# Attention without picks by TensorE, and node layers, normalizations and weight loads in fewer scopes

## The chip, the cores and the metric

The kernel runs on one core of a Trainium2 chip. The metric is the device time of the whole program in microseconds (us). The core has five engines that matter here: TensorE (PE, with its weight loads as PEld), VectorE (DVE), ScalarE (ACT), GpSimd (POOL) and SyncE (SP), each with its own instruction queue. They meet only through semaphores.

## What is computed

A graph has N = 3125 nodes with D = 128 features and E = 100000 edges, sorted by their target `dst`. Four graph networks are applied in turn, each as a residual step with a layer norm over the features:

```python
x = layernorm(x + L0(x))   # three times: h = x + sum of neighbours; relu(h@W1+b1)@W2+b2; batch norm
x = layernorm(x + L1(x))   # three GATv2 layers, 4 heads of 32
x = layernorm(x + L2(x))   # hypergraph: nodes -> 625 hyperedges -> nodes
x = layernorm(x + L3(x))   # messages silu([x_src, x_dst, w] @ mW1 + mb1) @ mW2, summed by dst; update network
```

One GATv2 layer is the part that this case turns on:

```python
xl, xr = h @ Wl + bl, h @ Wr + br                  # per node, 4 heads x 32
e      = leaky_relu(xl[dst] + xr[src], 0.2)        # per edge
logit  = einsum('ehc,hc->eh', e, att)
alpha  = softmax of logit over the edges of one dst
h_new  = segment_sum(alpha * xr[src], dst) + bias  # then layer norm, gelu, h + h_new
```

## The kernel before

**Tiling.** Nodes stand in 25 windows of P = 125 partitions. Edges stand in 800 tiles of 125, four tiles are a quad (200 quads). A step works on one quad for one window; there are 224 steps (a quad that reaches into two windows is worked on twice), in 14 blocks of 16. `program` calls the stages in order: `prepare`, `layer0`, `prepare_runs`, `layer1`, `layer2`, `layer3`. Every helper opens a `Scope`; at a scope's end all engines meet, and idle time that ends there is shown as ended by PEq L119.

**One attention** (`attention`, L650, called three times by `layer1`). `attention_rows` has written the rows of `xr` with four more columns (132 floats, 528 bytes) to `row_table` in DRAM. Each engine then runs its own list:

- GpSimd (`gather_quads`, L558) fetches the rows of the sources: one indirect DMA for each tile (L567), into a ring of RING = 20 quads. Before each quad it waits until SyncE has counted that place free (`kept`).
- SyncE (`pass_quads`, L571) frees a quad once the step that used it last is weighed (L579 waits for that), 18 quads behind, and tells TensorE when a quad's rows have landed (`here`).
- TensorE spreads the targets' rows over the edges with a one-hot (L854, three bf16 parts), adds the gathered rows (L857), and a block later sums the weighted rows per node (L868).
- VectorE makes the logits (L999, L1003, L1006), the softmax of a block (L1028 to L1082), weighs the rows (L1014, `rows` by `tail`, both in SBUF) and adds sums to `acc` (L1022).
- ScalarE widens one-hots (L741) and loads them.

In the first block VectorE only makes logits, then softmax; from the second block on, step k's logits and step k - 16's weighing alternate. After the last softmax a block of weighing remains.

**Picks.** PICK = 4: of every fourth quad the last tile, 50 tiles of 800, is not gathered. ScalarE loads the sources of several such tiles, spread over all partitions, and lays them in PSUM; VectorE compares them with node numbers (`point`, L968) in three cuts of 9, 8 and 8 windows, which gives 25 one-hots in `hot_n`; TensorE multiplies each with its window of `xr` (`pick`, L876) and sums up the 25 products; ScalarE takes the result out of PSUM and stores it to `picked_rows` in DRAM (`store_picked`, L757), and SyncE fetches it from there into the ring (`fetch`). The first two picked tiles come before the first step, and four follow in each block; the last two blocks have none. `hot_n` lies in the space of the features `ft`, so `attention_rows` first saves `ft` to DRAM (L2465) and SyncE copies it back at the end of `attention` (L722). `message_sums` in `layer3` has picks of its own (every second quad).

**Between the attentions.** A node layer of `layer0` is a scope for the first product (`linear_features`, L264, Relu by ScalarE), one for the second, one for batch norm (VectorE), and one that turns features back to nodes (`to_nodes`, L212). `normalize` (L274) and `normalize_to_features` (L335) compute statistics per window (25 `bn_stats`), 25 aggregations (L304), a root (ScalarE), a reciprocal, and 25 scalings (L315), all but the root on VectorE. Weights are loaded by `load` (L155, a scope of its own, L164) where a layer begins; the pair counts for hyperedges are loaded inside `sums_to_hyperedges`, by SyncE, and first used at L1993.

Of the kernel before, what the change touches and what calls it, by code (L numbers as in the profile page):

```python
# [14 lines left out]
N = 3125  # L15
# [151 lines left out]

def move_nodes(nc, dst, src):
# [105 lines left out]
def normalize(nc, y, eps, before=None, gain=None, shift=None, func=None, after=None, store=None):  # L274


    with Scope(nc) as sc:
        stats = sc.sb("stats", [P, WIN, 6])
        moments = sc.sb("moments", [P, WIN, 2])
        std = sc.sb("std", [P, WIN])  # L280
        rstd = sc.sb("rstd", [P, WIN])
        names = ("step", "stats_ready", "moments_ready", "std_ready", "centered", "scaled", "activated")
        step, stats_ready, moments_ready, std_ready, centered, scaled, activated = (sc.sem(x) for x in names)
        stored = sc.sem("stored")
        block = sc.block()

        if store is not None:
            @block.sync
            def _(sp):
                for w in range(0, WIN, FIVE):  # L290
                    sp.wait_ge(scaled, w + FIVE)
                    wide(sp, store[:, w:w + FIVE, :], y[:, w:w + FIVE, :], stored)
                sp.wait_ge(stored, 16 * len(PIECES) * (WIN // FIVE))

        @block.vector
        def _(dve):
# [3 lines left out]
            for w in range(WIN):  # L300
                dve.bn_stats(stats[:, w, :], y[:, w, :]).then_inc(stats_ready, 1)  # L301
            dve.wait_ge(stats_ready, WIN)
            for w in range(WIN):
                dve.bn_aggr(moments[:, w, :], stats[:, w, :]).then_inc(moments_ready, 1)  # L304
            dve.wait_ge(moments_ready, WIN)
            dve.wait_ge(std_ready, 1)  # L306
            link(dve.reciprocal(rstd[:, :], std[:, :]))  # L307
            if gain is not None:
                for w in range(WIN):
                    dve.scalar_tensor_tensor(out=y[:, w, :], in0=y[:, w, :], scalar=moments[:, w, 0:1], in1=gain,  # L310
                                             op0=ALU.subtract, op1=ALU.mult).then_inc(centered, 1)
                dve.wait_ge(centered, WIN)
            for w in range(WIN):
                if gain is None:
                    dve.tensor_scalar(y[:, w, :], y[:, w, :], moments[:, w, 0:1], rstd[:, w:w + 1], ALU.subtract, ALU.mult).then_inc(scaled, 1)  # L315
                else:
                    dve.scalar_tensor_tensor(out=y[:, w, :], in0=y[:, w, :], scalar=rstd[:, w:w + 1], in1=shift,
                                             op0=ALU.mult, op1=ALU.add).then_inc(scaled, 1)
            dve.wait_ge(scaled, WIN)
            if func is not None:  # L320
                dve.wait_ge(activated, WIN // FIVE)
            if after:
                after(dve, link)

        @block.scalar
        def _(act):
            act.wait_ge(moments_ready, WIN)
            act.activation(std[:, :], moments[:, :, 1], ACT.Sqrt, bias=eps[0:P, :]).then_inc(std_ready, 1)  # L328
            if func is not None:
                for w in range(0, WIN, FIVE):  # L330
                    act.wait_ge(scaled, w + FIVE)
                    act.activation(y[:, w:w + FIVE, :], y[:, w:w + FIVE, :], func).then_inc(activated, 1)


def normalize_to_features(nc, g, y, gain, shift, func, dst, onto=False):  # L335

    with Scope(nc) as sc:
        stats = sc.sb("stats", [P, WIN, 6])
        moments = sc.sb("moments", [P, WIN, 2])
        std = sc.sb("std", [P, WIN])  # L340
        rstd = sc.sb("rstd", [P, WIN])
        grown = sc.sb("grown", [D, N]) if onto else dst
        bank = sc.ps("bank", [128, GROUPS, 512])
        names = ("step", "stats_ready", "moments_ready", "std_ready", "scaled", "turned", "activated")
        step, stats_ready, moments_ready, std_ready, scaled, turned, activated = (sc.sem(x) for x in names)
        block = sc.block()
        part = lambda q: slice(4 * q * P, 4 * q * P + span(q))

        @block.vector
        def _(dve):  # L350
# [6 lines left out]
            for w in range(WIN):  # L357
                dve.bn_stats(stats[:, w, :], y[:, w, :]).then_inc(stats_ready, 1)
            dve.wait_ge(stats_ready, WIN)
            for w in range(WIN):  # L360
                dve.bn_aggr(moments[:, w, :], stats[:, w, :]).then_inc(moments_ready, 1)
            dve.wait_ge(moments_ready, WIN)
            dve.wait_ge(std_ready, 1)
            link(dve.reciprocal(rstd[:, :], std[:, :]))
            for q in range(GROUPS):
                for w in windows(q):
                    dve.tensor_scalar(y[:, w, :], y[:, w, :], moments[:, w, 0:1], rstd[:, w:w + 1], ALU.subtract, ALU.mult).then_inc(scaled, 1)
# [7 lines left out]
        def _(pe):  # L375
            for q in range(GROUPS):
                pe.wait_ge(scaled, windows(q)[-1] + 1)
# [2514 lines left out]
```

## Time and profile before

| | us |
|---|---|
| median of 3 runs (6266.87 to 6272.21) | 6271.84 |
| the profiled execution's own time | 6260.92 |
| its span in the trace | 6259.1 |
| PE / DVE / POOL / ACT busy | 4801.3 / 4168.9 / 3669.9 / 1521.6 |

The profile shows one execution. The three attentions lie at 1081 to 2253, 2359 to 3530 and 3638 to 4809 us, and `message_sums` from about 5130 to 6190 us. A slice in the page's 40 slices is 156.5 us. "Idle before" of a group names what ended the wait of the engine just before it; "issue" is time in which the profile shows nothing that the engine waited for.

### The profile page before, as it was taken

What the parts mean: (1) busy time and instruction counts of PE and PEld (TensorE: products, weight loads), DVE (VectorE), ACT (ScalarE), POOL (GpSimd) and SP (SyncE); (2) the same over time, 40 slices, a digit from 0 to 9 for tenths busy, and PEclk for the clock granted to TensorE, in tenths of its full rate; (3) what the DMA queues carried; (4) which work ended last, traced back from release to release, by engine and by line L of the source; (5) the groups of instructions that cost most, each with busy time, mean ns of one, the idle gap of its engine ahead of it and who ended that gap; (6) DMA issues with size and microseconds to landing.
All of it is one profiled execution on the core that took longest, in us unless ns stands there. A gap on an engine that the chain in (4) does not pass through costs nothing. (4 is left out here: it accounts for less than half of the span.)

```text
span 6259.1 us, 144041 instructions
## 1 busy us (share of the span) xinstructions
PE 4801.3 (77%) x38223; PEld 4209.8 (67%) x38224; DVE 4168.9 (67%) x8933; ACT 1521.6 (24%) x3777; POOL 3669.9 (59%) x3022
## 2 busy tenths in 40 slices
PE   7878884788888756888887568888886349988874
PEld 5764443677787756778877458777875338877764
DVE  8989115777777667777776577777775657656544
ACT  4765001011111120111111101111111104444443
POOL 0000000787787836878878457878785017777774
PEclk9998996899999978999999879999998679999987
DMA  6863441333333323333333233333333124444442
GB/s 163 220 186 125 127 126 33 81 98 100 99 99 98 100 80 80 99 98 102 103 99 101 80 76 100 100 99 100 98 100 93 30 56 117 121 113 114 113 109 67
DMA packets 697472, 642.34 MB, mean 103 GB/s; under 512 B 247063, under 2 KB 637612, under 8 KB 696540
## 3 DMA queue, kind: packets, MB, share of 16 engines
q0 software_dynamic: 240480, 224.74, 15.5%
q10 hardware_dynamic: 283209, 250.20, 13.5%
q1 hardware_dynamic: 173619, 165.34, 9.9%
q8 instruction: 87, 1.43, 0.1%
q14 instruction: 77, 0.63, 0.0%
HBM read 530.33 MB, written 106.38 MB: 102 GB/s over the span
## 5 line engine op out<-in xcount | busy, mean ns | idle before, releaser
L567 POOL DMA_INDIRECT rows<-row_table,now x2250 | 2788.9, 1239 | 1594.6 <-issue 1515.3
L567 POOL DMA_INDIRECT rows<-node_table,now x700 | 848.0, 1211 | 534.0 <-issue 527.9
L868 PE MATMUL sums<-both,hot 125*125 125x137 f32 x5376 | 798.1, 294 | 167.4 <-DVE both L1014 124.8
L868 PEld LDWEIGHTS sums<-both,hot 125*125 125x125 f32 x5376 | 758.3, 198 | 249.2 <-issue 190.0
L999 DVE SCALAR_TENSOR_TENSOR z<-zp,own 125x512 f32<-125x512 f32 x672 | 463.8, 690 | 649.4 <-PE zp L857 644.6
L857 PE MATMUL zp<-rows,ident 125*125 x2700 | 777.0, 412 | 59.1 <-SPq L592 58.2
L854 PE MATMUL zp<-parts,hot_t 125*125 x8100 | 627.5, 228 | 233.6 <-issue 180.1
L876 PE MATMUL turn<-xr,ft 125*125 125x132 f32 x5700 | 747.9, 289 | 70.0 <-DVE ft L968 68.7
L876 PEld LDWEIGHTS turn<-xr,ft 125*125 125x125 f32 x5700 | 724.2, 201 | 75.1 <-DVE ft L968 71.0
L854 PEld LDWEIGHTS zp<-parts,hot_t 125*125 125x125 bf16 x8100 | 587.1, 140 | 271.0 <-issue 268.9
L741 ACT CAST hot<-hot 125x500 f32<-125x500 bf16 x672 | 408.7, 608 | 1449.7 <-PE sums L868 766.0
L968 DVE TENSOR_TENSOR ft<-turn,nodes 125x1000 f32<-125x1000 f32 (+1 forms) x450 | 559.4, 1244 | 97.0 <-ACT turn L751 49.6
L857 PEld LDWEIGHTS zp<-rows,ident 125*125 125x125 f32 x2700 | 468.6, 194 | 116.0 <-issue 64.3
L1313 PE MATMUL mixture<-row_parts,at 125*125 125x384 bf16 x2500 | 465.8, 340 | 88.1 <-DVE at L1370 87.8
L1014 DVE TENSOR_TENSOR both<-rows,xl 125x512 f32 (+1 forms) x672 | 461.1, 687 | 93.2 <-PE sums L868 87.5
L1003 DVE TENSOR_REDUCE both<-z 125x16 f32<-125x512 f32 x672 | 456.8, 680 | 1.6
L1313 PEld LDWEIGHTS mixture<-row_parts,at 125*125 125x125 bf16 x2500 | 339.2, 142 | 163.5 <-issue 55.6
L1407 DVE TENSOR_TENSOR pb<-zp,rows 125x512 f32<-125x512 f32 x224 | 154.5, 690 | 417.2 <-SPq L592 382.9
L1370 DVE TENSOR_TENSOR at<-spread_srcs,nodes 125x1625 bf16<-125x1625 f32 x200 | 356.0, 1781 | 21.4 <-PE mixture L1313 15.1
L1649 DVE TENSOR_SCALAR hot<-nodes,both 125x522 bf16<-125x522 f16 x896 | 315.4, 416 | 20.6 <-PE bank L1688 20.2
L1688 PE MATMUL bank<-hot,hot_dst 125*125 125x261 bf16 x1792 | 262.3, 291 | 68.7 <-DVE hot L1649 43.3
L1303 PE MATMUL zp<-own_parts,hot_t 128*125 x2688 | 218.8, 233 | 116.8 <-DVE pb L1407 108.1
(466 smaller groups left out, 5851.5 us busy)
## 6 DMA issues: line engine op xcount, KB each, us to landing
hot_t<-hots_t ACTq DMA_DIRECT2D x902, 122.1 KB
hot<-hots ACTq DMA_DIRECT2D x896, 122.1 KB
counts<-pairs SPq DMA_DIRECT2D x55, 685.1 KB
rows<-row_table,now POOLq DMA_INDIRECT x2250, 3.5
spread_slots<-slot_table POOLq DMA_DIRECT2D x56, 488.3 KB
hots_t<-hot_t SPq DMA_DIRECT2D x112, 218.8 KB
hots<-hot_dst SPq DMA_DIRECT2D x112, 218.8 KB
pairs<-cells SPq DMA_DIRECT2D x25, 685.1 KB
```

Source lines behind the costliest of these rows:

```text
L567: pool.indirect_dma_start(rows[:, q, j, :], None, table, bass.IndirectOffsetOnAxis(ap=now[:, n, lane + j:lane + j + 1], axis=0)).then_inc( ...
L741: act.copy(hot32[:, q % 2, :], hot[:, q, :]).then_inc(made, 1)
L854: pe.matmul(zp[:, p, j, 0:ROW], hot_t[:, q, j * P:(j + 1) * P], own[part], start=part == 0 and j % 2 == 0, stop=False, skip_group_check=True)
L857: ins = pe.matmul(zp[:, p, 2 * half:2 * half + 2, 0:ROW], g.ident[0:P, 0:P], rows[:, bass.ds(at, 1), 2 * half:2 * half + 2, :].rearrange(" ...
L868: ins = pe.matmul(sums[:, p, 0:ACCW], hot32[:, p, j * P:(j + 1) * P], values[:, p, j, :], start=j == 0, stop=j == HALF - 1)
L876: ins = pe.matmul(bank, hot_n[:, w, :], xr[:, w, :], start=w == 0, stop=w == WIN - 1)
L968: dve.tensor_tensor(hot_n[:, lo:hi, :], src, each(nodes[:, lo:hi], P), ALU.is_equal).then_inc(noded, 1)
L999: dve.scalar_tensor_tensor(out=z[:, p, :, :], in0=zp[:, p, :, 0:D], scalar=0.0, in1=rows_of(own_att, HALF), op0=ALU.max, op1=ALU.mult).the ...
L1003: dve.tensor_reduce(bent[:, p, :, :], z[:, p, :, :].rearrange("p j (h c) -> p j h c", h=HEADS), AX_X, ALU.add).then_inc(reduced, 1)
L1014: dve.tensor_tensor(values[:, q % 2, :, 0:D].rearrange("p j (h c) -> p j h c", h=HEADS), rows[:, bass.ds(at, 1), :, 0:D].rearrange("p a j ...
L1313: ins = pe.matmul(mixture[:, p, 0:3 * D], hot_n[:, w, :], row_parts[:, w, :, :].rearrange("p k f -> p (k f)"), start=w == 0, stop=w == WIN ...
L1370: dve.tensor_tensor(hot_n[:, lo:hi, :], src, each(nodes[:, lo:hi], P), ALU.is_equal).then_inc(noded, 1)
```

## The change

Two parts.

*Attention.* The picks go: `gather_quads` gets no list of picked quads, so all 800 tiles of an attention are gathered, and the comparisons, the products, the loads of sources, and the store and fetch of picked rows are taken out of every engine's list. `ft` is no longer saved and copied back. `message_sums` keeps its picks.

```diff
         def _(pool):
-            gather_quads(pool, table, rows, now, held_up, staged, kept, rows_in, PICKED)
+            gather_quads(pool, table, rows, now, held_up, staged, kept, rows_in)
...
-            pass_quads(sp, g, now, staged, rows_in, here, kept, weighted, HELD, PICKED, 2, fetch, fetched, fetching)
-            sp.wait_ge(mixed, len(CUTS) * (PICKS + 1))
-            sp.dma_start(ft[:, :], g.features).then_inc(returned, 16)
-            sp.wait_ge(returned, 16)
+            pass_quads(sp, g, now, staged, rows_in, here, kept, weighted, HELD)
...
-            def pick(t, r, bank=mixture):
-                pe.wait_ge(noded, len(CUTS) * t + r + 1)
-                if r == 0 and not (isinstance(t, int) and t == 0):
-                    pe.wait_ge(evicted, t)
-                for w in range(*CUTS[r]):
-                    ins = pe.matmul(bank, hot_n[:, w, :], xr[:, w, :], start=w == 0, stop=w == WIN - 1)
-                ins.then_inc(mixed, 1)
...
-                dve.tensor_tensor(hot_n[:, lo:hi, :], src, each(nodes[:, lo:hi], P), ALU.is_equal).then_inc(noded, 1)
...
         def _(sp):
-            sp.dma_start(g.features, ft[:, :]).then_inc(moved, 16)
```

*Scopes.* A class `Moments` takes the place of the 25 aggregations by a few instructions over all 25 windows. `normalize` scales 15 windows on VectorE and 10 on ScalarE, stores in pieces as they come, and lets SyncE load weights for the next layer (`loads`); `normalize_to_features` gives ScalarE every fourth window. `node_layer` is one scope for two products, batch norm and the turn to nodes; the third adds into `x` as it evicts. The loads of layer 1's weights move to the start of `prepare_runs` on SyncE, those of layers 2 and 3 into the `normalize` of the layer before; the counts for hyperedges are loaded at the start of `layer2`; three rows of the edge weight's vector move into `layer3_rows`.

```diff
+class Moments:
+    def vector(self, dve, link, y):
+        even, odd = (self.stats[:, :, 3 * n:3 * n + 3] for n in range(2))
+        mean, half, var = (t[:, :].unsqueeze(2) for t in (self.mean, self.half, self.var))
+        for w in range(WIN):
+            dve.bn_stats(self.stats[:, w, :], y[:, w, :]).then_inc(self.stats_ready, 1)
+        dve.wait_ge(self.stats_ready, WIN)
+        dve.tensor_tensor(half, even[:, :, 1:2], odd[:, :, 1:2], ALU.subtract).then_inc(self.joined, 1)
+        dve.tensor_tensor(var, even[:, :, 2:3], odd[:, :, 2:3], ALU.add).then_inc(self.joined, 1)
+        dve.tensor_tensor(mean, even[:, :, 1:2], odd[:, :, 1:2], ALU.add).then_inc(self.joined, 1)
+        dve.wait_ge(self.joined, 3)
+        link(dve.scalar_tensor_tensor(out=half, in0=half, scalar=0.25, in1=half, op0=ALU.mult, op1=ALU.mult))
+        dve.scalar_tensor_tensor(out=var, in0=var, scalar=1.0 / D, in1=half, op0=ALU.mult, op1=ALU.add).then_inc(self.var_ready, 1)
+        link(dve.tensor_scalar(self.mean[:, :], self.mean[:, :], 0.5, None, ALU.mult))
+        dve.wait_ge(self.std_ready, 1)
+        link(dve.reciprocal(self.rstd[:, :], self.std[:, :]))
+        link(dve.scalar_tensor_tensor(out=self.off[:, :], in0=self.mean[:, :], scalar=-1.0, in1=self.rstd[:, :], op0=ALU.mult, op1=ALU.mult))
...
 def normalize(...):
+            moments.vector(dve, link, y)
+            dve.sem_inc(ranged, 1)
+            for w in range(near):
+                moments.by_vector(dve, y, w).then_inc(scaled, 1)
...
+            for w in range(near, WIN):
+                moments.by_scalar(act, y, w).then_inc(scaled_too, 1)
...
 def normalize_to_features(...):
             for q in range(GROUPS):
+                for w in far(q):
+                    moments.by_scalar(act, y, w).then_inc(scaled_too, 1)
+                if q > 0:
+                    act.wait_ge(turned, q)
+                    act.activation(grown[:, part(q - 1)], bank[:, q - 1, 0:span(q - 1)], func, bias=shift, scale=gain).then_inc(activated, 1)
...
+def node_layer(nc, g, ft, ht, w1, w2, cols, dst, onto=False):
+        def _(pe):
+            for q in range(GROUPS + 1):
+                if q < GROUPS:
+                    if q >= 4:
+                        pe.wait_ge(active, q - 3)
+                    pe.matmul(bank[:, 2 * q % 8, 0:span(q)], w1, ft[:, part(q)], start=True, stop=True).then_inc(first, 1)
+                if q > 0:
+                    pe.wait_ge(active, q)
+                    if q > 4:
+                        pe.wait_ge(biased, q - 4)
+                    pe.matmul(bank[:, (2 * q - 1) % 8, 0:span(q - 1)], w2, ht[:, part(q - 1)], start=True, stop=True).then_inc(second, 1)
+            pe.wait_ge(biased, GROUPS)
...
+            for q in near:
+                dve.tensor_scalar(ht[:, part(q)], ft[:, part(q)], gain[:, :], back[:, :], ALU.mult, ALU.subtract).then_inc(scaled, 1)
+            for q in evicts[0]:
+                dve.wait_ge(turned, q + 1)
+                if onto:
+                    evict(lambda rows, got: dve.tensor_tensor(rows, got, rows, ALU.add), q)
...
         def _(sp):
+            fetch_all(sp, loads, loaded)
             sp.wait_ge(taken, 1)
```

## Rows read from the trace of the kernel before

**Rows 1.** The page's 40 slices: busy tenths of TensorE and GpSimd.
```profile
PE   7878884788888756888887568888886349988874
POOL 0000000787787836878878457878785017777774
```
**Rows 2.** Groups by line: GpSimd in the first attention; over the span, from the page.
```profile
L567 POOL DMA_INDIRECT rows<-row_table,now x750 | 929.6, 1239 | 897.7 <-issue 870.3 <-SPq L579 27.4
...
L567 POOL DMA_INDIRECT rows<-node_table,now x700 | 848.0, 1211 | 534.0 <-issue 527.9
```
**Rows 3.** Timeline of GpSimd: start, us, engine, line, operation, tiles, [idle before].
```profile
1081.41 1.28 POOL L567 DMA_INDIRECT rows<-row_table,now  x1 [655.72 <-issue]
...
1208.02 1.21 POOL L567 DMA_INDIRECT rows<-row_table,now  x1 [10.52 <-SPq L579]
...
2251.78 1.21 POOL L567 DMA_INDIRECT rows<-row_table,now  x1 [0.30 <-issue]
...
5129.89 1.21 POOL L567 DMA_INDIRECT rows<-node_table,now  x1 [320.77 <-issue]
```
**Rows 4.** Groups by line and shape, whole span, three layers.
```profile
L999 DVE SCALAR_TENSOR_TENSOR z<-zp,own 125x512 f32<-125x512 f32 x672 | 463.8, 690 | 649.4 <-PE zp L857 644.6 <-DVE acc L1073 2.0 <-issue 0.4
...
L968 DVE TENSOR_TENSOR ft<-turn,nodes 125x1000 f32<-125x1000 f32 x300 | 360.0, 1201 | 4.0 <-PE turn L876 4.0
...
L968 DVE TENSOR_TENSOR ft<-turn,nodes 125x1125 f32<-125x1125 f32 x150 | 199.7, 1331 | 93.0 <-ACT turn L751 49.6 <-issue 27.9 <-PE turn L876 12.7
...
L876 PE MATMUL turn<-xr,ft 125*125 125x132 f32 x5700 | 747.9, 289 | 70.0 <-DVE ft L968 68.7 <-ACT both L757 1.3
...
L876 PE MATMUL sums<-xr,ft 125*125 125x132 f32 x1800 | 233.7, 290 | 12.3 <-DVE acc L1022 12.3
```
**Rows 5.** Windows: us, PE, PEld, DVE, ACT, POOL busy, granted clock, DMA share, GB/s.
```profile
1081.40:2253.00 1171.60, 953.44 (x7942) 886.75 (x7943) 827.89 (x1755) 183.02 (x504) 929.62 (x750) 0.94 0.38 97
2070.00:2250.00 180.00, 132.90 (x1033) 119.44 (x1031) 108.74 (x264) 29.10 (x80) 144.30 (x118) 0.89 0.38 101
```
**Rows 6.** Timeline of the first and of the third node layer.
```profile
652.06 7.04 PE L264 MATMUL bank<-ft,w 128*128 128x500 f32 x14 [9.45 <-PEq L119]
...
660.15 5.49 PE L264 MATMUL bank<-ht,w 128*128 128x500 f32 x14 [1.05 <-PEq L119]
...
675.58 4.68 PE L212 MATMUL bank<-ident,ht 128*125 128x128 f32 x25 [9.94 <-PEq L119]
...
681.43 0.27 DVE L1918 MEMSET zero<- 125x256 uint32 x1 [6.37 <-PEq L119]
...
943.10 8.29 PE L264 MATMUL bank<-ft,w 128*128 128x500 f32 x14 [5.70 <-PEq L119]
...
974.14 3.49 DVE L2448 TENSOR_TENSOR x<-x,cur 125x3200 f32<-125x3200 f32 x1 [6.80 <-PEq L119]
```
**Rows 7.** Timeline of layer 0's normalization.
```profile
982.63 1.76 DVE L304 BATCH_NORM_AGGREGATE moments<-stats 125x2 f32<-125x6 f32 x25
...
985.21 6.50 DVE L315 TENSOR_SCALAR x<-x,moments,rstd 125x128 f32<-125x128 f32 x25
```
**Rows 8.** Timeline where layers 1, 2 and 3 begin, and at the hyperedges' counts.
```profile
1028.48 0.61 DVE L2385 COPY whole_down<-edge 4x896 f32<-4x896 f32 x1
...
1038.14 4.20 PE L191 MATMUL bank<-ident,x 125*128 125x125 f32 x25 [17.82 <-PEq L119]
...
4935.69 0.29 SPq L164 DMA_DIRECT2D hw<-n_L_gnn_hyperedge_weight  x1
...
4955.07 0.88 SPq L152 DMA_DIRECT2D counts<-pairs  x2
...
4975.95 3.55 PE L1993 MATMUL turn<-ident,counts 125*125 125x125 bf16 x25 [19.31 <-DMA counts<-pairs]
...
5090.90 0.41 SPq L164 DMA_DIRECT2D m<-in_L_gnn_mW  x1
...
5101.64 5.07 PE L191 MATMUL bank<-ident,x 125*128 125x125 f32 x25 [36.87 <-PEq L119]
```

More of the change, by code:

```diff
@@ new lines, in normalize, with _ @@
+def normalize(nc, y, eps, before=None, store=None, loads=()):
+    near = 3 * FIVE
+    with Scope(nc) as sc:
+        moments = Moments(sc)
+        names = ("step", "ranged", "scaled", "scaled_too")
+        step, ranged, scaled, scaled_too = (sc.sem(x) for x in names)
+        stored, loaded = sc.sem("stored"), sc.sem("loaded")
+        block = sc.block()
+        @block.sync
+        def _(sp):
+            fetch_all(sp, loads, loaded)
+            if store is not None:
+                for n, w in enumerate((0, near, FIVE, near + FIVE, 2 * FIVE)):
+                    if w < near:
+                        sp.wait_ge(scaled, w + FIVE)
+                    else:
+                        sp.wait_ge(scaled_too, w - near + FIVE)
@@ L299, in _ @@
                 before(dve, link)
[L300 to L321, printed above, removed]
@@ L322, in _ @@
-            if after:
-                after(dve, link)
+            moments.vector(dve, link, y)
+            dve.sem_inc(ranged, 1)
+            for w in range(near):
+                moments.by_vector(dve, y, w).then_inc(scaled, 1)
+            dve.wait_ge(scaled, near)
         @block.scalar
         def _(act):
[L327 to L332, printed above, removed]
+            moments.scalar(act, eps)
@@ L355, in add_on @@
                 dve.tensor_tensor(dst[:, part(q)], dst[:, part(q)], grown[:, part(q)], ALU.add)
[L357 to L364, printed above, removed]
+            moments.vector(dve, link, y)
+            dve.sem_inc(ranged, 1)
             for q in range(GROUPS):
-                for w in windows(q):
-                    dve.tensor_scalar(y[:, w, :], y[:, w, :], moments[:, w, 0:1], rstd[:, w:w + 1], ALU.subtract, ALU.mult).then_inc(scaled, 1)
+                for w in near(q):
+                    moments.by_vector(dve, y, w).then_inc(scaled, 1)
                 if onto and q >= 2:
@@ L376, in _ @@
             for q in range(GROUPS):
-                pe.wait_ge(scaled, windows(q)[-1] + 1)
+                pe.wait_ge(scaled, sum(len(near(r)) for r in range(q + 1)))
+                if far(q):
+                    pe.wait_ge(scaled_too, sum(len(far(r)) for r in range(q + 1)))
                 for w in windows(q):
@@ L887, in softmax @@
                 ins.then_inc(turned, 1)
-                if late_pick is not None:
-                    hold(pe, accd, after(BSTEPS * b - 1), held_up_too)
-                    pick(late_pick, 0, late)
                 hold(pe, ends_ready, b + 1, held_up_too)
@@ L2805, in _ @@
         def _(sp):
+            for k in range(3):
+                sp.dma_start(pb[P + k:P + k + 1, :, :], edge_row).then_inc(loaded, 16)
             sp.wait_ge(stored, 1)
```

446 lines of the change are left out of this document (196 added, 250 removed).

## Prediction, made before the result was known

> **What bounds the kernel now.** I read the slices of the page first, to see which stretches look alike; then the groups by line, for what fills them; then the timeline of single engines where one stretch gives way to the next. In the slices GpSimd is busy in four long blocks, three of them one attention each, and TensorE is busy there too, so that either could set the pace [rows 1]. The groups decide it. In one attention GpSimd issues 750 indirect gathers of 1.239 us; its idle time there holds only 27.4 us that end on SyncE, and the rest is a fixed step between two gathers [rows 2]. In message_sums, 700 gathers of the same kind take 1.211 us each, and (534.0 - 320.8)/699 = 0.305 us of idle lies between two of them [rows 2, 3]: a bare cycle of 1.516 us. From the first gather of the first attention to its last pass 2251.78 - 1081.41 = 1170.4 us, 749 cycles [rows 3]. Of these 749 x 1.516 = 1135.5 are bare, 750 x (1.239 - 1.211) = 21.0 are gathers slowed by something, and 13.9 are waits for a free place in the ring, 10.5 of them one wait at the 76th gather [rows 3]. So GpSimd is never long without work: an attention lasts as long as its list of gathers. VectorE waits for TensorE (644.6 us over the three layers), TensorE is busy 953.4 of 1171.6 us, and both keep up [rows 4, 5]. Between the blocks the work goes from engine to engine with little overlap; there a removed step is worth its whole length.
>
> **Part one, attention.** Removed per layer: 50 rows of one-hots that choose one tile in 16, that is 150 VectorE comparisons, 50 x 25 products, and the DMAs that carry sources in and picked rows out and back. Over the layers that is 360.0 + 199.7 us of VectorE and 747.9 + 233.7 us of TensorE [rows 4]. All of it lies beside the gathers and is worth nothing on the path. Added: the 50 tiles are gathered, 800 gathers a layer in place of 750. They stand on the engine that sets the pace, at 50 x 1.516 = 75.8 us a layer.
>
> What comes back: the 10.5 us wait. Gather 76 waits until the first tiles are weighed, after the whole first block and its softmax. The first block loses its one-hots at the start (six comparisons of 1.2 to 1.3 us, 7.5 us of VectorE, before the own rows are cut [rows 4], and twelve more beside the steps) and GpSimd reaches the 21st quad only after 80 gathers, 5 x 1.516 = 7.6 us later than after 75. Both together exceed 10.5, and the later waits of 0.5 to 2.8 us had their cause in the work that goes. I take all 13.9 back. Kept at either end: 0 and 13.9.
>
> The 21.0 us of slowed gathers are not shown apart by a row. They can stay, go, or grow with the gathers to 22.4. Message_sums also builds one-hots on VectorE from PSUM and its gathers stay at 1.211 [rows 2], so I put the slowing on the steps that stay and keep 21.0. The Trainium skill, "SBUF — State Buffer", section "Who interferes with whom", says that a VectorE instruction with two SBUF inputs contends with a GpSimd one that reads SBUF, and one with a single SBUF input, outside the two-port modes, does not; the one-hots have one operand in PSUM, the weighing by `rows` and `xl` (L1014) has two in SBUF, and it stays. By that rule the sum is the one here; were the one-hots the cause, it would be 63 us less, which is the second rival.
>
> So a layer grows by 75.8 - 13.9 = 61.9 us and three by 186. Bounds: 3 x 50 x 1170.4/749 = 234 if waits and slowing keep their share; 3 x (75.8 - 34.9) = 123 if both vanish. On the queues SP loses two fetches for each picked quad and ACT two stores, and the 1.6 MB copy of `ft` out before each attention and back at its end goes; the copy back is issued while the last steps run. I count 0; the bound is 0 to 3 us gained. After the last gather the remaining steps are what they were, since the last two blocks have no one-hots now either.
>
> **Part two, the scopes.** *Node layers (3).* Now two products, the statistics and the turn to nodes are four scopes: 652.06 to 681.43, 29.4 us; the third, from 943.10 to the end of the addition at 977.63, takes 34.5 [rows 6]. Fused, the second product follows the first bank by bank, so ScalarE's and VectorE's passes lie beside TensorE. Left are TensorE's 7.04 + 5.49, an estimated 2.4 for the moments' chain of small instructions (for scale, root and reciprocal in a normalization take 985.21 - 984.39 = 0.82 [rows 7]), 0.4 for the first scaled piece, 4.68 for the turn and 0.6 for the last eviction: 20.6. The third has 8.29 for 7.04 and adds into x in the eviction: 22.4. With 29.4 taken for the second too, the saving is 8.8 + 8.8 + 12.1 = 30. The added waits stand in TensorE's queue (each second product behind ScalarE's Relu of its bank, with the next first product queued behind it); at one bank a turn they could eat half: bounds 15 and 40, where 40 is TensorE's work alone.
>
> *Normalizations (4).* From the aggregation to the end of the scaling pass 9.1 us [rows 7]. The 25 aggregations (1.76) become some six small instructions, about 1.0; of the 25 scalings 15 stay on VectorE, 15/25 x 6.50 = 3.9, and ten go to ScalarE beside them. With root, reciprocal and the new offset: 6.0, a saving of 3.1. In the last one SP's stores come piece by piece and hide part of it: 1.8. Sum 11, bounds 4 and 17. *Normalizing into features (4).* The same moments, but ScalarE already follows TensorE there, so the windows given to it stand before its Gelu or Silu in one queue: 3.5 gained, bounds -4 and 16.
>
> *Weights.* Layer 1's ten loads now fill 1029.09 to 1038.14 [rows 8]; moved to the start of prepare_runs on SP, ahead of its four stores, they have 37 us of VectorE work above them, from 991.7 to 1029.1 [rows 7, 8]: 9.0 - 0.6 = 8.4. Layer 3's 10.7 us [rows 8] go under layer 2's last normalization, and its three edge rows to SP in layer3_rows, ahead of a store that waits for the first product anyway: 10.6. Uncovered, each would cost its old length. Layer 2's four loads go the same way, and its counts, issued at 4955.07 and first used at 4975.95, are issued where those loads stand now, at 4935.69 [rows 8]. They have the SP queue to themselves, so TensorE starts at 4935.8 + 20.9 = 4956.7: 19.3, loads included. What may be late next there is VectorE's cutting of y, which I allow 5 us: bounds 14 and 19. Weights in all: 38, bounds 30 and 39.
>
> **Sum.** 30 + 11 + 3.5 + 38 = 83 given back (bounds 45 and 112), 186 taken: +103. Against the profiled execution (6260.9 us, span 6259.1) that is 6364; the median of the runs shown lies 10.9 us above that execution, so the median becomes 6271.8 + 103 = 6375.
>
> **Rivals.**
> 1. Waits and slowed gathers keep their share. For it: VectorE's step (L1014) and the rows' landing would now keep step with each other, and the block's softmax still holds up the ring. Against: the waits' cause goes. +234 - 83 = +151: 6423.
> 2. The slowing goes with the one-hots: each gather 1.211. For it: VectorE is freed of 187 us a layer. Against: message_sums has one-hots and none of it. +123 - 83 = +40: 6312.
> 3. TensorE's clock. Its work in a layer falls to 953.4 - (747.9 + 233.7)/3 = 626 us, and with more idle time the granted clock may fall: it is 0.94 over the attention and 0.89 from 2070 us on, the end without one-hots, which holds gathers as closely [rows 5]. At the lower of the levels 1.2 and 2.4 GHz throughout, 626 x 0.94/0.5 = 1177 us, with the present 218 us of idle 1395 in place of 1232: +489 beyond the forecast, 6864. Below 0.75 or so TensorE would begin to decide; nothing in rows 5 is near it.
> 4. The other side: the scopes give back what the gathers take. The place is the stretch outside the four blocks, the mechanism overlap across the removed barriers; it decides from 186 - 13 = 173 us on, or from 110 if rival 2's gathers hold too. Against: my upper bound for all scopes is 112, so it takes both ends at once: 123 - 112 = +11, 6283, no change.
> 5. The scopes don't do what they say: fused layers run in turn and loads are still waited for, 25 us given back. +161: 6433.
>
> **Chances.** Forecast 63% (its own range 6340 to 6405), rival 1 15%, rival 2 10%, rival 3 3%, rival 4 4%, rival 5 5%. A measurement of this kernel tells some 0.2% (12.5 us) from no change. Only rival 4 lies inside that or below: slower 96%, within 3%, faster 1%. The range 6318 to 6430 holds the forecast, rival 1 and the near side of 2 and 5.
>
> **What would show it.** GpSimd: 800 gathers from first to last in about 1232 us, mean near 1.237, hardly a wait on SyncE; 1211 or 1250 speaks for rivals 2 or 1. No `ft<-turn` comparisons, TensorE busy near 626 of 1232 us, granted clock above 0.75. Node layers near 21 and 22 us from first product to the next scope; no idle of 9 and 11 us ahead of the two turns of x; TensorE's wait for counts down to a few us. The prediction is wrong if gathers come closer than 1.51 us, if GpSimd waits for TensorE, or if the scopes give back under 45 or over 112.

## The result, and the profile after

The changed kernel takes 6377.26 us in the median of 8 runs (6368.88 to 6388.02), against 6271.47 us before: 1.0173 times, 95% interval 1.0161 to 1.0185. The forecast was 6375. The profiled execution took 6382.19 us, span 6380.5. That is 121 us above the profiled execution of before, while the medians differ by 106: executions of one kernel lie up to 20 us apart, so a stage is compared between traces, and a total between medians.

The page's slices of the changed kernel, TensorE, GpSimd and the granted clock:

```profile
PE   7879884666766655666766646666666368988875
...
POOL 0000003888888828888888548888888007777774
PEclk9999996787877776877777767877887678999986
```

A slice is now 159.5 us. Against [rows 1] the first attention's block on GpSimd begins one slice earlier, the blocks are fuller (mostly 8, where 7 and 8 took turns), and TensorE is emptier and slower in them. GpSimd's group in the first attention, then the page's group of message_sums:

```profile
L593 POOL DMA_INDIRECT rows<-row_table,now x800 | 993.4, 1242 | 858.5 <-issue 846.0 <-SPq L605 12.5
...
L593 POOL DMA_INDIRECT rows<-node_table,now x700 | 848.0, 1211 | 502.5 <-issue 497.4
```

GpSimd's timeline: the first gather, the 81st (the first that needs a used place of the ring) and the last.

```profile
1040.84 1.46 POOL L593 DMA_INDIRECT rows<-row_table,now  x1 [614.97 <-issue]
...
1165.35 1.21 POOL L593 DMA_INDIRECT rows<-row_table,now  x1 [0.31 <-issue]
...
2276.53 1.21 POOL L593 DMA_INDIRECT rows<-row_table,now  x1 [0.30 <-issue]
```

From first to last gather the three attentions take 1235.7, 1231.1 and 1228.5 us, where [rows 3] gave 1170.4 (1169.4 and 1169.7 in the other two): 185.9 us more. No idle of GpSimd in them is longer than 0.54 us: the 10.5 us wait of [rows 3] is gone. The clock and the busy times of the first attention (columns as in [rows 5]):

```profile
1040.80:2278.00 1237.20, 801.67 (x5462) 706.94 (x5462) 646.93 (x1607) 163.94 (x443) 993.35 (x800) 0.79 0.33 88
```

Outside the attentions the trace gives back 64.5 us: 40.6 before the first gather (1040.84 for 1081.41), 31.4 between the third attention and message_sums, while the two stretches between attentions grew by 3.6 and 2.5 and the tail by 1.4. The timeline of the first and third node layer and of the normalization after it:

```profile
648.83 3.45 PE L2326 MATMUL bank<-ft,w 128*128 128x500 f32 x4 [9.38 <-PEq L119]
...
661.11 0.72 DVE L2362 TENSOR_SCALAR ft<-bank,cols 128x500 f32<-128x500 f32 x1
...
662.58 0.86 DVE L2365 BATCH_NORM_STATS2 stats<-ft 128x6 f32<-128x500 f32 x2
...
665.90 4.47 PE L2339 MATMUL bank<-ident,ht 128*125 128x128 f32 x25 [4.79 <-DVE ht L2376]
...
671.26 0.27 DVE L1795 MEMSET zero<- 125x256 uint32 x1 [0.51 <-PEq L119]
...
924.65 3.67 PE L2326 MATMUL bank<-ft,w 128*128 128x500 f32 x4 [5.96 <-PEq L119]
...
944.96 2.85 DVE L2380 TENSOR_TENSOR x<-bank,x 125x512 f32<-125x512 f32 x5 [0.16 <-PE bank L2339]
...
953.37 0.20 DVE L296 TENSOR_TENSOR half<-stats 125x25 f32<-125x25 f32 x1
...
955.39 3.93 DVE L312 TENSOR_SCALAR x<-x,mean,rstd 125x128 f32<-125x128 f32 x15 [0.15 <-DVE off L305]
```

The rows that answer to [rows 8], where layers 1, 2 and 3 begin:

```profile
996.12 0.61 DVE L2258 COPY whole_down<-edge 4x896 f32<-4x896 f32 x1
...
997.26 4.23 PE L199 MATMUL bank<-ident,x 125*128 125x125 f32 x25 [9.30 <-PEq L119]
...
5083.64 0.84 SPq L152 DMA_DIRECT2D counts<-pairs  x2
...
5096.54 0.45 PE L2634 MATMUL turn<-ident,w 128*128 128x128 f32 x1 [40.74 <-PEq L119]
...
5106.21 3.58 PE L1865 MATMUL turn<-ident,counts 125*125 125x125 bf16 x25 [2.73 <-DVEq L1767]
...
5217.39 3.94 DVE L312 TENSOR_SCALAR x<-x,mean,rstd 125x128 f32<-125x128 f32 x15
...
5221.87 4.76 PE L199 MATMUL bank<-ident,x 125*128 125x125 f32 x25 [23.05 <-PEq L119]
```

### The profile page after: what moved, and what is told of

It reads as the page before. It is cut to its first block and busy times, and to the rows that moved or that the text cites. A ratio compares the mean times of both kernels' runs of the same rounds, so it can differ in the third digit from the quotient of the medians.

```text
span 6380.5 us, 124935 instructions
## 1 busy us (share of the span) xinstructions
PE 4357.0 (68%) x30723; PEld 3684.2 (58%) x30724; DVE 3623.0 (57%) x8316; ACT 1473.7 (23%) x3625; POOL 3849.3 (60%) x3172
## 3 DMA queue, kind: packets, MB, share of 16 engines
q10 hardware_dynamic: 254649, 235.22, 12.3%
## 5 line engine op out<-in xcount | busy, mean ns | idle before, releaser
L593 POOL DMA_INDIRECT rows<-row_table,now x2400 | 2968.1, 1237 | 1566.7 <-issue 1533.7
L812 PE MATMUL zp<-rows,ident 125*125 x2700 | 978.9, 496 | 545.6 <-SPq L618 542.6
L899 DVE SCALAR_TENSOR_TENSOR z<-zp,own 125x512 f32<-125x512 f32 x672 | 465.0, 692 | 1370.0 <-PE zp L812 1341.8
L823 PEld LDWEIGHTS sums<-both,hot 125*125 125x125 f32 x5376 | 887.8, 227 | 163.3 <-issue 82.7
L809 PE MATMUL zp<-parts,hot_t 125*125 x8100 | 731.5, 250 | 354.3 <-DVE both L906 243.4
L823 PE MATMUL sums<-both,hot 125*125 125x137 f32 x5376 | 915.5, 323 | 57.9 <-ACT hot L750 30.2
L812 PEld LDWEIGHTS zp<-rows,ident 125*125 125x125 f32 x2700 | 572.6, 236 | 659.5 <-issue 578.5
L809 PEld LDWEIGHTS zp<-parts,hot_t 125*125 125x125 bf16 x8100 | 697.1, 161 | 405.0 <-issue 400.2
L903 DVE TENSOR_REDUCE both<-z 125x16 f32<-125x512 f32 x672 | 456.7, 680 | 1.6
L1092 ACT ACTIVATE onehot<-hot,ew 125x125 f32<-125x125 bf16 x896 | 283.3, 387 | 77.2 <-issue 50.9
L1180 PEld LDWEIGHTS zp<-own_parts,hot_t 128*125 128x125 bf16 x2688 | 203.1, 145 | 134.5 <-issue 134.0
L918 DVE TENSOR_TENSOR acc<-acc,sums 125x137 f32 x672 | 194.6, 290 | 138.8 <-PE sums L823 103.6
```

Of the source, the lines that this page charges most:

```text
L593: pool.indirect_dma_start(rows[:, q, j, :], None, table, bass.IndirectOffsetOnAxis(ap=now[:, n, lane + j:lane + j + 1], axis=0)).then_inc( ...
L809: pe.matmul(zp[:, p, j, 0:ROW], hot_t[:, q, j * P:(j + 1) * P], own[part], start=part == 0 and j % 2 == 0, stop=False, skip_group_check=True)
L812: ins = pe.matmul(zp[:, p, 2 * half:2 * half + 2, 0:ROW], g.ident[0:P, 0:P], rows[:, bass.ds(at, 1), 2 * half:2 * half + 2, :].rearrange(" ...
L823: ins = pe.matmul(sums[:, p, 0:ACCW], hot32[:, p, j * P:(j + 1) * P], values[:, p, j, :], start=j == 0, stop=j == HALF - 1)
L899: dve.scalar_tensor_tensor(out=z[:, p, :, :], in0=zp[:, p, :, 0:D], scalar=0.0, in1=rows_of(own_att, HALF), op0=ALU.max, op1=ALU.mult).the ...
L903: dve.tensor_reduce(bent[:, p, :, :], z[:, p, :, :].rearrange("p j (h c) -> p j h c", h=HEADS), AX_X, ALU.add).then_inc(reduced, 1)
```

## The experiments

**1. The second part alone: scopes_only.** The changed kernel with `attention` and `attention_rows` of before.

```diff
-            gather_quads(pool, table, rows, now, held_up, staged, kept, rows_in)
+            gather_quads(pool, table, rows, now, held_up, staged, kept, rows_in, PICKED)
...
+            sp.dma_start(g.features, ft[:, :]).then_inc(moved, 16)
```

> The second part alone: the changed kernel with the attention of before (picks, 750 gathers, ft saved and copied back). Theory: the two parts add up and the scopes' gain does not hang on the attention; the medians give 186 - 106 = 80 us for it, so about 6191 us, ratio to before 0.987, each attention 1170 us from first gather to last. Rival 1: the lower TensorE clock of the pickless attention ate part of the scopes' gain (the profile of the changed kernel shows 64.5, not 80); at the clock of before the scopes then give 85 to 95 us: 6176 to 6186. Rival 2: the scopes give under 45 us and the attention costs less than read from the gathers: above 6226 us.

Measured: 6200.04 us against 6272.20, ratio 0.9893 (0.9878 to 0.9908), which is 67 us less (58 to 77) and 13 short of the 80 expected. Its stretches outside the attentions (and outside message_sums, which keeps its length) give 1617.8 us against 1689.7 before, 71.9 less; its attentions are 10 us longer than before in sum: their waits for the ring grew from 39.1 to 46.8 us and their slowed gathers by 2.3; why the waits grew is not shown. The two stretches between attentions, from the last gather to the next first one, stand at 107.7 and 107.9 us, as before (107.4 and 109.7), where the changed kernel has 111.0 and 112.2. Over all traces the six stretches with picks have 107.4 to 109.7 us, mean 108.2, and the eighteen without 106.8 to 114.2, mean 111.3: what grew there came with the attention, not with the scopes, but not in every execution. Rival 2 falls. The 85 to 95 us of rival 1 aren't there either; only those few us at the ends are.

**2. The first part alone: picks_out_only.** The kernel before with `attention`, `attention_rows` and `pass_quads` of the changed one (the diff above, turned round).

> The first part alone: the kernel before with the attention of the changed kernel (800 gathers, no picks, ft not saved). Theory: 50 more gathers a layer at 1.516 us less the 13 us of ring waits, 3 x 62 = 186 us, and 6 to 10 us more at the ends of the attentions, where TensorE runs at the lower clock: 6457 to 6468 us, ratio 1.030 to 1.031. Rival 1: waits and slow gathers keep their share: +234, 6505 us. Rival 2: the parts do not add up: with 6191 for the other part alone this one would be away from 6457 by more than 15 us.

Measured: 6459.47 us, ratio 1.0294 (1.0280 to 1.0308), 184 us more (176 to 193); attentions of 1234.8, 1230.2 and 1230.7 us, 112.1 and 114.1 between them. The parts add up: 0.9893 x 1.0294 = 1.0184, inside the interval of both together, if only just. Both rivals fall.

**3. The slowed gathers: weigh_psum.** The changed kernel; the weighing reads the weights where TensorE's transposes left them.

```diff
-                                  tail[:, bass.ds(HALF * AHEAD * i + HALF * q, HALF), 0:HEADS].unsqueeze(3)...
+                                  turn[0:P, 0, 0:HEADS * BT].rearrange("p (h s) -> p s h", h=HEADS)[:, bass.ds(HALF * AHEAD * i + HALF * q, HALF), :].unsqueeze(3)...
```

> The changed kernel, with the weighing on VectorE (rows by weights) reading the weights where TensorE left them in PSUM, and not their copy in SBUF; so it has one SBUF input in place of two. Theory: the slowed gathers (72 to 83 a layer over 1.3 us, 19 to 26 us a layer) are those that start under this instruction; they go, all gathers take 1.211 us, an attention is 799 x 1.516 = 1211 us in place of 1229 to 1236: 55 to 70 us less, 6307 to 6322 us, ratio to before 1.006 to 1.008. Rival 1: the slowing comes from something else in the attention (the weight copies, ScalarE's casts, the reduce of 512 elements): 6377 us as before this edit, ratio 1.017. Rival 2: any VectorE write in SBUF slows a gather's start: half of it stays, 6345 us.

Measured: 6331.37 us, ratio 1.0098 (1.0082 to 1.0113) where the changed kernel has 1.0173: some 47 us less, short of the 55 to 70 expected. GpSimd in the first attention, and the weighing by form:

```profile
L593 POOL DMA_INDIRECT rows<-row_table,now x800 | 971.6, 1214 | 861.4 <-issue 845.8 <-SPq L605 15.5
```
```profile
L910 DVE TENSOR_TENSOR both<-rows,turn 125x512 f32 x504 | 342.9, 680 | 72.0 <-PE sums L823 66.2 <-issue 5.7
```

The weighing takes as long as before (680 ns, 686 in the changed kernel), but the mean gather falls from 1242 to 1214 ns and the attentions to 1214.1, 1213.0 and 1212.8 us, 55.5 less in sum. For each gather one can look which VectorE instruction was running when it began. In the changed kernel, of 2400 gathers in the three attentions 273 began under the weighing, and 174 of them took over 1.3 us; the other 43 of the 217 that took so long began under other instructions with two SBUF inputs or under a cast. With the weights in PSUM 289 began under the weighing, and none took over 1.3 us; 32 such gathers are left in all, under other instructions with two SBUF inputs (24) and that cast (8, of 17 that began under it). Of 535 gathers that began there under the two long instructions with one SBUF input (L899, L903) none was slow. So it is the second SBUF input, not VectorE's being busy.

How long a gather takes follows from when it begins. A weighing and a gather of the changed kernel that begins under it:

```profile
1160.25 0.69 DVE L910 TENSOR_TENSOR both<-rows,xl 125x512 f32<-125x512 f32 x1 [0.32 <-issue]
1160.48 1.54 POOL L593 DMA_INDIRECT rows<-row_table,now  x1 [0.30 <-issue]
```

The gather ends 1.08 us after the weighing does, and so do 201 of the 273 (1.08 to 1.10): they lose what is left of the weighing but 0.13 us. The 50 that began in its last 0.13 us lost nothing. Of the 22 that began in its first 0.05 us eight took 1.72 us; the other 14 lost nothing, and there the weighing took 0.72 to 0.77 us in place of 0.69. So the one that comes second waits. This is what the Trainium skill, "SBUF — State Buffer", section "Who interferes with whom", says of a VectorE instruction with two SBUF inputs beside a GpSimd one that reads SBUF: an exclusive lock on the shared port pair. The trace agrees for the gather, by the numbers above. It differs the other way round: a weighing is not held for a gather's 1.21 us, for the 421 that began 0.2 to 1.2 us into one took 0.69 us at most.

**4. TensorE's load and clock: busy_pe.**

```diff
+                    if q:
+                        for w in range(*CUTS[q - 1]):
+                            pe.matmul(turn[0:P, 1, 0:ROW], g.ident[0:P, 0:P], xr[:, w, :], start=w == 0, stop=w == WIN - 1)
                     spread_rows(k + 1, GROUP * b + i + (q + 1) // AHEAD, (q + 1) % AHEAD, places[q])
```

> The changed kernel with 25 more products of the picks' shape for each four steps of blocks 2 to 14 on TensorE (identity by a window of xr, into a PSUM bank that nobody reads); no comparison, no DMA and no wait is added. It puts back the load that the picks had on TensorE, alone. Theory: the gathers set the pace, so the attention stays at 1229 to 1236 us; the granted clock in it goes back from 0.80 to about 0.95, and the 3.6 and 2.5 us by which the two stretches between attentions grew shrink to 0 to 1; in all 0 to 12 us less than the changed kernel, 6365 to 6377 us. Rival 1: TensorE's load was what made the gathers wait for the ring before: 10 us a layer come back, 6400 to 6410 us. Rival 2: the low clock costs more than the ends show: under 6360 us.

Measured: 6391.39 us, ratio 1.0192 (1.0178 to 1.0206), not told apart from the changed kernel's 1.0173, and over the 6365 to 6377 us expected. Its first attention:

```profile
1044.10:2281.00 1236.90, 974.15 (x8017) 906.18 (x8018) 645.61 (x1602) 163.24 (x441) 993.06 (x800) 0.88 0.34 88
```

TensorE is as busy as with the picks, its clock 0.88 for 0.79 (0.95 was expected), and the attentions stay at 1235.4, 1229.9 and 1233.3 us: neither load nor clock sets their pace, and rival 1 falls. In the first attention the last softmax begins 10.4 us after the last gather, where it is 11.9 in the changed kernel and 9.0 before; but the added products stand between the last steps too, and the stretches between attentions did not shrink (112.0 and 112.6), which I had expected. So it gives back only part of what is lost at the ends, and isn't a clean test of the clock there.

**5. The changed kernel again: after_again.**

> The changed kernel as it is, once more, beside the others: 6377 us, ratio to before 1.016 to 1.0185; its profile tells how much of the 64.5 us given back outside the attentions in the first profile is the execution's own: 60 to 80 us.

Measured: 6386.56 us, ratio 1.0175 (1.0161 to 1.0189). Its stretches outside the attentions sum to 1635.2 us, the first profile's to 1625.2, before 1689.7: the give-back net of all losses is 55 to 65 us by traces, at and under the lower end of what was expected.

**6. The ring's margin: ring19.**

```diff
-    sp.sem_inc(kept, RING)
+    sp.sem_inc(kept, credit)
...
-            pass_quads(sp, g, now, staged, rows_in, here, kept, weighted, HELD)
+            pass_quads(sp, g, now, staged, rows_in, here, kept, weighted, HELD, credit=RING - 1)
```

> The changed kernel with one place less counted free at the start of an attention (19 quads of 20). Theory: the ring's first wait went by a narrow margin: in the changed kernel the first quad is weighed 119.4 us after the first gather and its place is free 2.3 us later, at 121.7, and the 81st gather is asked for at 121.9 to 122.3; with 19 places the 77th gather is asked for 4 x 1.53 = 6 us earlier, so a wait of 4 to 6 us a layer comes back at gather 77 and at few others: 12 to 20 us in all, 6389 to 6397 us. Rival: the shorter first block alone is worth the 10.5 us, and the wait stays away: 6377 us.

Measured: 6445.77 us, ratio 1.0268 (1.0252 to 1.0283), 58 us above the changed kernel. GpSimd at the 77th gather, 121.2 us after the first (1054.14), and its group in the first attention:

```profile
1175.31 1.21 POOL L593 DMA_INDIRECT rows<-row_table,now  x1 [3.23 <-SPq L605]
```
```profile
L593 POOL DMA_INDIRECT rows<-row_table,now x800 | 989.2, 1237 | 884.7 <-issue 848.5 <-SPq L605 36.2
```

The wait came back where it was expected, so the margin there is narrow; it is 3.2 to 4.0 us in the three attentions, a little under the 4 to 6 expected. The gather begins 0.95 us after the first weighing ends (120.2 us after the first gather), not 2.3, and in the changed kernel the 81st is asked for at 123.3 to 124.2 us, not 121.9 to 122.3: there the margin is 2 to 3 us. But it is narrow in later blocks too: gathers 305, 361 and 589 wait 4.9, 4.2 and 6.5 us, and an attention loses 20 us, three to five times what I expected. The changed kernel runs free of ring waits by less than the time of one quad, in several places.

**7. VectorE alone in normalize_to_features: ntf_vector.**

```diff
-        near = lambda q: windows(q)[0:3]
-        far = lambda q: windows(q)[3:]
+        near = lambda q: windows(q)
+        far = lambda q: windows(q)[4:]
```

> The changed kernel with all windows of the normalization into features scaled by VectorE again, the moments as in the changed kernel. Theory: ScalarE's shares of 0.48 us stand in its queue before each Gelu and set the pace where nothing is added on; from the first instruction of the moments to the next scope 11.36 us becomes 10.3 to 10.7 in the first attention's and in the update's (before: 10.98), and in the two that add on 12.29 becomes 13.0 to 13.6 (before: 13.78). In all no change that the median shows. Rival: the moments' chain is what is slow, and 11.36 stays.

Measured, in one execution: 10.42 and 10.46 us where nothing is added on (11.41 and 11.38 in the changed kernel), as expected; 14.57 and 14.54 us in the two that add on, a miss on the slow side (12.29 and 12.26; before 13.78 and 13.75). Its ScalarE in the third:

```profile
5037.98 1.28 ACT L412 ACT_TABLE_LOAD   x1 [3.15 <-PE bank L400]
5039.27 2.09 ACT L412 ACTIVATE grown<-bank,norm 128x500 f32<-128x500 f32 x3
```

The load of Gelu's table stands behind the wait for TensorE when ScalarE has no share before it; with a share it is loaded earlier, beside VectorE (2.9 us after the first instruction of the moments in the changed kernel, 4.4 here). So ScalarE's shares cost 1 us in two of the four places and give 2.3 in the others, part of it by chance of where the table is loaded.

**8. Two terms taken away: old_node_layers and late_counts.** `layer0` of the kernel before in the changed kernel; and the counts loaded inside `sums_to_hyperedges` again.

```diff
-            @block.sync
-            def _(sp):
-                wide(sp, counts[:, :, :], pairs[0:low, :, :].rearrange("w p n -> p w n"), counts_in)
...
 def sums_to_hyperedges(...)
+        @block.sync
+        def _(sp):
+            wide(sp, counts[:, :, :], pairs[0:low, :, :].rearrange("w p n -> p w n"), counts_in)
```

> The changed kernel with the node layers of the kernel before (two products, batch norm and the turn to nodes in four scopes, the sum with x in a step of its own). It takes the first term of the give-back away. The prediction's term: 30 us back, 6416 us by the 6386 last measured of the changed kernel, ratio to before 1.0223. By the rows of the two traces (29.4, 30.9 and 34.5 us before, 22.4, 24.2 and 23.2 after) it is 25: 6411 us, ratio 1.0215; the first attention's first gather 25 us later. Rival: the scopes' ends overlap with what follows and less than half is lost: under 6398 us.

> The changed kernel with the hyperedges' counts loaded inside sums_to_hyperedges again, where the kernel before loads them; layer 2's four weight loads stay early. The prediction counted 19.3 us for counts and weights together; the two traces show 40.3 us from the place of the loads to TensorE's first turn of the counts before, and 22.6 after. Theory: the transfer's 20 us lie bare again except for the cutting of y, TensorE waits 15 to 19 us for it; 12 to 16 us more than the changed kernel (part of the 17.7 was the weights), and the step before it gets 3 to 4 us shorter, since it no longer runs beside the transfer: 6396 to 6402 us, ratio 1.019 to 1.020. Rival: the transfer was waited for at another place all the time, and nothing changes: 6386 us.

Measured: 6402.83 us, ratio 1.0207 (1.0193 to 1.0221), and 6392.77 us, ratio 1.0199 (1.0185 to 1.0213). The first is 20 us above the changed kernel with an uncertainty of 12, so the time alone does not tell 25 from 30, nor rule the rival out; its first gather comes at 1068.27 us, against 1040.8 to 1046.0 in eight traces with the new layers (1054.1 in ring19's), which speaks for 25. The second is 15 us above, with the same uncertainty. In its trace the place of the wait is seen, and what the early load had cost:

```profile
5090.40 0.45 PE L2633 MATMUL turn<-ident,w 128*128 128x128 f32 x1 [36.86 <-PEq L119]
...
5116.44 3.58 PE L1870 MATMUL turn<-ident,counts 125*125 125x125 bf16 x25 [19.09 <-DMA counts<-pairs]
```

TensorE waits 19.1 us for the counts again, and the root's scope begins 5.0 us after `look_up` ends; with the load beside it that took 8.85 us. VectorE's first instruction of that scope, in late_counts, in the changed kernel and in busy_pe:

```profile
5090.41 0.18 DVE L2638 TENSOR_SCALAR dv<-weight 125x25 f32<-125x25 f32 x1 [4.99 <-PEq L119]
```
```profile
5096.55 0.18 DVE L2639 TENSOR_SCALAR dv<-weight 125x25 f32<-125x25 f32 x1 [8.85 <-PEq L119]
```
```profile
5099.50 0.18 DVE L2642 TENSOR_SCALAR dv<-weight 125x25 f32<-125x25 f32 x1 [2.12 <-PEq L119]
```

The three traces without a load there give 5.0 to 5.5 us, eight with it 8.8 to 9.6, and busy_pe, which has it too, 2.1. In the wait of the changed kernel and of late_counts the profile has three packets, 32 KB, on the queues that it calls "instruction" (q8 and q14), which begin about 3 us before the scope's first instruction; in busy_pe it has none. So the extra time seems to be that of fetching instructions behind the load; no run takes the fetch away by itself.

**9. A version that beats both: picks_psum.** scopes_only, weights read from PSUM, and the comparison turned round: node numbers in PSUM, sources in SBUF, so each has one SBUF input.

```diff
-        wide_srcs = turn[0:P, 0, 0:GROUP * P]
+        wide_srcs = sc.sb("wide_srcs", [P, GROUP * P])
+        node_at = turn[0:P, 0, HEADS * BT:HEADS * BT + WIN]
...
-                dve.tensor_tensor(hot_n[:, lo:hi, :], src, each(nodes[:, lo:hi], P), ALU.is_equal).then_inc(noded, 1)
+                dve.tensor_tensor(hot_n[:, lo:hi, :], src, each(node_at[:, lo:hi], P), ALU.is_equal).then_inc(noded, 1)
```

> Picks (750 gathers a layer), the shorter scopes, and the weighing on VectorE with its weights in PSUM; the comparisons keep one operand in PSUM too (the node numbers now, and the sources in SBUF). Theory: the two effects are independent, so the 20 us a layer of slowed gathers go here as well, less 1 to 2 us by which the ring's wait at the 76th gather grows: attentions of 1150 to 1156 us, 55 us under the 6200 of the scopes alone: 6143 us (6135 to 6155), ratio to before 0.978 to 0.981. Rival: with the one-hots there, two more VectorE instructions a step slow gathers, and only a third goes: 6180 us.

Measured: 6160.09 us, ratio 0.9819 (0.9806 to 0.9832). GpSimd in the first attention:

```profile
L593 POOL DMA_INDIRECT rows<-row_table,now x750 | 911.3, 1215 | 866.1 <-issue 834.2 <-SPq L605 31.9
```

That is 17 us over the 6143 expected, and outside its range. Gathers fall to 1215 ns as in experiment 3, but the attentions only to 1158 us, not 1150 to 1156: the ring waits grew from 15.6 to 19.2 us a layer in the mean, since faster gathers reach the same softmax sooner.

## Why the prediction was right, by its steps

*What bounds the attention.* Right, and shown: GpSimd's list. Picks out adds 184 us alone, TensorE's load moves nothing, a faster gather moves the attention by what the gathers gain.

*800 gathers, +61.9 us a layer.* Measured +65.3, +61.7 and +58.8, in sum 185.9 for 186. The 10.5 us wait went by both of the causes named, with little to spare (2.7 us). The first weighing ended 125.7 us after the first gather before and ends at 120.1 now (5.6 us; I had put 7.5 us on the one-hots before the own rows alone), and the gather that needs the place comes 7.6 us later: 13.2 against 10.5. The first block gained less than VectorE's removed work, since it now waits for rows: its 16th step's logits end 98.9 us after the first gather (108.7 before), and from there to the end of the first weighing it takes 21.2 us, 17.0 before. The difference is one wait: TensorE takes the rows of the next step before it turns the logits for the softmax.

```profile
1142.92 1.63 PE L812 MATMUL zp<-rows,ident 125*125 x4 [4.29 <-SPq L618]
1144.34 1.04 PE L829 MATMUL turn<-ident,both 125*64 125x125 f32 x4
```

The slow gathers stayed, as forecast (64.1 us over the three layers before, 61.6 now); rival 2 was out, and experiment 3 shows why.

*After the last gather "the remaining steps are what they were".* This step failed. The changed kernel's TensorE after the last gather, then that of before; the last row of each is the begin of the softmax:

```profile
2281.04 2.12 PE L812 MATMUL zp<-rows,ident 125*125 x4 [4.21 <-SPq L618]
2282.95 2.03 PE L823 MATMUL sums<-both,hot 125*125 125x137 f32 x8
2284.77 1.53 PE L809 MATMUL zp<-parts,hot_t 125*125 x12
2286.09 1.51 PE L812 MATMUL zp<-rows,ident 125*125 x4
2287.44 1.10 PE L823 MATMUL sums<-both,hot 125*125 125x137 f32 x8
2288.38 0.59 PE L829 MATMUL turn<-ident,both 125*64 125x125 f32 x4
```
```profile
2252.03 1.55 PE L857 MATMUL zp<-rows,ident 125*125 x4 [4.44 <-SPq L592]
2253.36 2.03 PE L868 MATMUL sums<-both,hot 125*125 125x137 f32 x8
...
2256.30 1.10 PE L857 MATMUL zp<-rows,ident 125*125 x4
2257.24 1.10 PE L868 MATMUL sums<-both,hot 125*125 125x137 f32 x8
...
2260.76 0.59 PE L886 MATMUL turn<-ident,both 125*64 125x125 f32 x4
```

In both TensorE begins on the last quad's rows 4.5 us after the last gather began. Before, its wait of 4.4 us came one quad earlier; it was slow after it too (2.03 us for eight products), and had the upper level (2.4 GHz) back for the last quad (1.10); the softmax begins 9.0 us after the last gather. Now the wait of 4.2 us stands before the last quad itself: TensorE does the same instructions in up to twice the time, and the softmax begins at 11.9: 2.9 us later, and 3.2 and 2.0 in the other two attentions. From the last gather to the softmax the granted clock is 0.71 in all three, 0.81, 0.96 and 0.83 before. The price is not fixed: ntf_vector, old_node_layers and late_counts have the same attention, and in five of their nine TensorE's last wait lasts 1.1 to 2.5 us, the clock there is 0.89 to 1.0, and the softmax begins 8.3 to 8.4 us after the last gather; in three the wait is 4.4 to 4.9 us, the clock 0.71 to 0.72, and the softmax begins at 11.9 to 12.3 (TensorE begins on the last rows about 1 us later in these, at 4.8 to 5.4 us for 3.8 to 3.9; the rest is its slower instructions). What makes the wait short or long in an execution is not shown. Rival 3 saw the mechanism (0.79 for 0.94 in the attention) but not this place; here it costs 2 to 3 us an attention, not 489 in all. Its limit of "0.75 or so" for the clock does not come out of its own numbers either: 626 x 0.94 us at full clock fit beside 218 us of idle in 1232 us down to 0.58. TensorE is busy 802 us, not 626, because its instructions are longer, and the pace of the gathers does not feel it (experiment 4).

*The scopes, 83 us.* By rows they give 74. Node layers: 22.4, 24.2 and 23.2 us for 29.4, 30.9 and 34.5, so 25 in place of 30. The chain from TensorE's last product to the first turn was the mis-sized term, put at 2.8 us: after that product (661.1) VectorE still has two banks' bias (the last a short one) and three banks' statistics to do, and TensorE starts at 665.90, 4.8 us. *Normalizations:* 3.1, 3.2 and 3.1 us as forecast, but 0.3 in the last, not 1.8: its ten stores take 6 us to issue and set its end. Sum 9.7 for 11. The chain up to the scaling got a little shorter (953.37 to 955.39, 2.0 us, against 2.6 [rows 7]); the greater gain, 2.6 us, is ScalarE's share of the scaling. *Into features:* -0.4, 1.5, 1.5 and -0.4, so 2.2 for 3.5, inside its bounds. *Weights:* 8.5, 17.7 and 10.7, so 36.9 for 38; the 1.6 us that lack at the counts are less than the 3.9 by which the early transfer lengthens the next scope's begin. VectorE's cutting of y is late next, as allowed for (2.73 us).

*The total.* The two profiled executions differ by 121.4 us; 186 - 74 = 112 of it is read from rows, and some 10 are left for the ends, 8.0 of them before the three softmaxes. The medians show 106, with an interval of 101 to 116: the profiled execution of before lies 10.6 us under its median and that of the changed kernel 4.9 above, and in which stages is not shown. So two of the terms were off by 9 and 10 us, in the same direction, and by its steps the forecast was 18 us too low for the traces that it was made from. That it meets the median within 3 us is luck; that it lies in its range is not. Rivals 4 and 5 stay out by both countings.

## What to carry to other kernels

When one engine's list of equal instructions sets the pace, an instruction put on it costs its full cycle, and a large saving on the engines beside it buys nothing. It may cost a little: an engine that idles more can come out of its last wait at the lower clock, just where the work becomes serial. And look for what lengthens the pacing instruction itself: one operand moved from SBUF to PSUM took some 47 us off here, where all the shorter scopes by themselves took off 67.

## What the runs showed of the hardware

- A gather of 125 rows of 528 bytes takes 1.211 us and the next begins 0.304 us later, in every kernel here. A gather that begins under VectorE's weighing with two SBUF inputs (0.69 us) ends 1.08 us after it: it loses what is left of the weighing but 0.13 us. With one of the inputs in PSUM none of 289 loses anything (experiment 3).
- A scope after a 3.9 MB load (the counts' 5 windows x 125 x 3132 numbers of 2 bytes) had been issued began 8.8 to 9.6 us after the work of the one before ended in eight traces, and after 5.0 to 5.5 us in three without the load; in busy_pe, where no packet of an instruction queue falls into the wait, after 2.1 us (experiment 8).
